# A four-layer graph network: the node stage of its interaction layer rebuilt

### Which function is being tuned?

```python
# third layer; x is split into 128 scalars and 128 vectors of three
pre = irrep_linear(x, W_pre0, b_pre0, W_pre1)          # near rows
n1 = jnp.sqrt(jnp.sum(x1 * x1, axis=-1) / 3.0)
g = silu(concatenate([x0, n1], -1) @ W_g1 + b_g1) @ W_g2 + b_g2
xg = merge_irreps(g[:, :MUL], x1 * g[:, MUL:, None])
x = irrep_linear(xg, W_nd0, b_nd0, W_nd1)              # own rows
self_x = x
...                                                    # edge messages, from pre and x
out = segment_sum(edge_feat, edge_dst, num_segments=1024) + self_x
out = irrep_linear(out, W_o0, b_o0, W_o1) + old_x
# fourth layer
counts = segment_sum(ones_like(src), src, num_segments=1024)
gamma = sums / counts[:, None]
```

### What was edited?

The neighbour counts are summed by VectorE in `gcn`, and eight matmuls there replace 64 products of the node stage. The loads are split into three groups with a semaphore each. The squares, gates and biases go by halves of the nodes; silu is one ScalarE function read from PSUM, and VectorE forms the gated vectors straight from PSUM. The near rows of single blocks are put between the gate products. The own rows are written into `c.sums`, where the edge stage adds its messages; the clearing of `c.sums` and the later addition of `c.own` go away.

```diff
 # gcn
+        by_target = in_block[:].rearrange("p b t -> p (b t)")[:, 0:N]
+        def sum_counts(dve):
+            to = by_target.rearrange("p (b i) -> p b i", i=P)
+            nc.vector.tensor_tensor(to, counts(c, 0, 0, NB), counts(c, 1, 0, NB), ALU.add).then_inc(numbers_summed, 1)
+            for k in range(2, NB):
+                dve.wait_ge(numbers_summed, k - 1)
+                nc.vector.tensor_tensor(to, to, counts(c, k, 0, NB), ALU.add).then_inc(numbers_summed, 1)
 ...  # PE, after the last output product
+                pe.wait_ge(numbers_summed, NB - 1)
+                for b in range(NB):
+                    last = nc.tensor.matmul(ps[3][:, b:b + 1], by_target[:, b * P:b * P + P], c.ones[:, 0:1],
+                                            start=True, stop=True)
+                last.then_inc(numbers_ready, 1)
 ...  # ACT, before root(act)
+                act.wait_ge(numbers_ready, 1)
+                nc.scalar.copy(c.numbers[:], ps[3][:, 0:NB]).then_inc(numbers_out, 1)
 ...  # DVE
                 fold_scores(dve, known)
+                sum_counts(dve)
 # interaction_nodes, PE
-            for b in range(NB):
-                for k in range(NB):
-                    last = nc.tensor.matmul(ps[5][:, b:b + 1], counts(c, k, b), c.ones[:, 0:1], start=(k == 0),
-                                            stop=(k == NB - 1))
-            last.then_inc(numbers_ready, 1)
 ...
-            pe.wait_ge(loaded, all_loaded)
-            pe.wait_ge(numbers_out, 1)
+            pe.wait_ge(front_in, FRONT)
 ...
+            def gate_first(half):
+                pe.wait_ge(norm_ready, half + 1)
+                for o in range(2):
+                    nc.tensor.matmul(ps[2 * o + half][:], w_g[:, 0, 0, o * P:o * P + P], x_t[:, 0, cut_of(half)],
+                                     start=True, stop=False)
+                    nc.tensor.matmul(ps[2 * o + half][:], w_g[:, 0, 1, o * P:o * P + P], length[:, cut_of(half)],
+                                     start=False, stop=True).then_inc(g1_ready, 1)
+            def gate_second(half):
+                if half == 0:
+                    pe.wait_ge(back_in, BACK)
+                pe.wait_ge(hid_ready, 2 * half + 2)
 ...
+            def own_rows_of(b):
+                half = b // FB
+                pe.wait_ge(gate_ready, half + 1)
+                pe.wait_ge(xg_ready, 3 * half + 3)
+                if b < 4:
+                    pe.wait_ge(near_out, NB)
+                else:
+                    pe.wait_ge(table_ready, b - 3)
 ...
+            near_rows_of(0)
+            near_rows_of(1)
+            gate_first(0)
+            near_rows_of(2)
+            gate_first(1)
+            near_rows_of(3)
+            near_rows_of(4)
+            gate_second(0)
+            near_rows_of(5)
+            near_rows_of(6)
+            gate_second(1)
+            near_rows_of(7)
+            for b in range(NB):
+                own_rows_of(b)
 # interaction_nodes, ACT
-                    nc.scalar.activation(expo[:, half, :], ps[u][:], ACT.Exp, bias=b_g_neg[:, o:o + 1],
-                                         scale=-1.0).then_inc(exp_ready, 1)
+                    nc.scalar.activation(hidden[:, o, blocks_of(half), :], blocked(ps[2 * o + half][:]), ACT.Silu,
+                                         bias=b_g[:, 0, o:o + 1]).then_inc(hid_ready, 1)
 ...
+            norm(0)
+            act.wait_ge(front_in, FRONT)
 ...  # p0_t, both halves
+            norm(1)
+            near_out_of(0)
+            near_out_of(1)
+            silu(0)
+            near_out_of(2)
+            silu(1)
+            near_out_of(3)
+            near_out_of(4)
+            near_out_of(5)
+            gate_scalars(0)
+            near_out_of(6)
+            near_out_of(7)
+            gate_scalars(1)
             for b in range(NB):
+                act.wait_ge(self_ready, b + 1)
+                nc.scalar.copy(c.sums[:, b, 1:FB, :], ps[4 + b % 4][:, 0:D - MUL].rearrange("p (f v) -> p f v", v=MUL)) \
+                    .then_inc(table_ready, 1)
 # interaction_nodes, DVE
-                    chain(nc.vector.tensor_scalar(e, e, 1.0, None, ALU.add))
-                    chain(nc.vector.reciprocal(e, e))
 ...
+                for m in range(3):
+                    nc.vector.scalar_tensor_tensor(x_gated[:, m, cut_of(half)], ps[2 + half][:], b_g[:, 1, 1:2],
+                                                   x_t[:, 1 + m, cut_of(half)], ALU.add, ALU.mult).then_inc(xg_ready, 1)
 ...
+            for half in range(2):
+                dve.wait_ge(self_ready, FB * half + FB)
+                nc.vector.tensor_tensor(c.sums[:, blocks_of(half), 0, :], blocked(ps[half][:]),
+                                        b_nd[:].unsqueeze(1).to_broadcast([P, FB, MUL]), ALU.add).then_inc(own_biased, 1)
 # interaction_nodes, SP
-            for b in range(0, NB, 2):
-                sp.wait_ge(table_ready, b + 2)
-                sp.dma_start(rows[:, b:b + 2, X_AT - P1_AT:], c.own[:, b:b + 2, :]).then_inc(stored, 16)
+            for b in range(NB):
+                sp.wait_ge(own_biased, b // FB + 1)
+                sp.wait_ge(table_ready, b + 1)
+                sp.dma_start(rows[:, b, X_AT - P1_AT:].rearrange("p (f v) -> p f v", v=MUL),
+                             c.sums[:, b, :, :]).then_inc(stored, 16)
 # interaction_edges, DVE
-            nc.vector.memset(c.sums, 0.0).then_inc(sums_cleared, 1)
 # interaction_out, DVE
-            for b in range(NB):
-                nc.vector.tensor_tensor(c.sums[:, b, :, :], c.sums[:, b, :, :],
-                                        c.own[:, b, :].rearrange("p (f v) -> p f v", f=FB), ALU.add) \
-                    .then_inc(own_added, 1)
```

More of the change, by code:

```diff
@@ L651, in gcn @@
         "records_step", "record_totals", "record_prefix", "record_counts_out", "supers_known", "places_known"))
+    numbers_summed, numbers_ready, numbers_out = (semaphore(c, n) for n in (
+        "numbers_summed", "numbers_ready", "numbers_out"))
     with ExitStack() as stack:
@@ L1134, in interaction @@
         c.w_2 = sbuf(c, "w_2", [2 * TPS * HID, 4 * MUL], F32, stack)
+        c.sums = c.pair[:, 0:NB * FB, 0, :].rearrange("p (b f) v -> p b f v", f=FB)
         interaction_nodes(c)
-        c.sums = c.pair[:, 0:NB * FB, 0, :].rearrange("p (b f) v -> p b f v", f=FB)
         interaction_edges(c)
@@ L1143, in interaction_nodes @@
     nc = c.nc
-    (loaded, turned, turned_out, step, square_ready, norm_ready, g1_ready, g1_out, act_ready, hid_ready, g2_ready,
-     g_ready, xg_ready, p0_ready, p0_out, near_ready, near_out, self_ready, table_ready, stored, exp_ready) = (
+    (front_in, back_in, late_in, turned, turned_out, step, square_ready, norm_ready, g1_ready, hid_ready, g2_ready,
+     gate_ready, xg_ready, p0_ready, p0_out, near_ready, near_out, self_ready, table_ready, stored) = (
         semaphore(c, "node_" + n) for n in (
[L1147 to L1151, removed]
+            "front_loaded", "back_loaded", "late_loaded", "turned", "turned_out", "step", "square_ready",
+            "norm_ready", "g1_ready", "hidden_ready", "g2_ready", "gate_ready", "gated", "p0_ready", "p0_out",
+            "near_ready", "near_out", "self_ready", "table_ready", "stored"))
+    f1_cleared, first_part, rest_step, own_biased = (semaphore(c, "node_" + n) for n in (
+        "f1_cleared", "first_part", "rest_step", "own_biased"))
     places_turned, places_out, places_made = (semaphore(c, "places_" + n) for n in ("turned", "out", "made"))
+    FRONT, BACK, LATE = 16 * 5, 16 * 6, 16 * 9
     with ExitStack() as stack, nc.Block() as block:
@@ L1166, in interaction_nodes @@
         x_t = sb("x_t4", [P, 4, N])
+        x_gated = sb("x_gated", [P, 3, N])
         length = sb("length", [P, N])
-        hidden, gate = (c.pair[:, n * 2 * NB:(n + 1) * 2 * NB, 0, :].rearrange("p (o b) i -> p o b i", o=2)
-                        for n in range(2))
+        square = sb("square", [P, 2, D])
+        hidden = c.pair[:, NB * FB:NB * FB + 2 * NB, 0, :].rearrange("p (o b) i -> p o b i", o=2)
+        gate = c.pair[:, NB * FB + 2 * NB:NB * FB + 3 * NB, 0, :]
         blocked = lambda ap: ap.rearrange("p (b i) -> p b i", i=P)
-        expo = sb("expo", [P, 2, D])
         p0_t = sb("p0_t", [P, N])
@@ L1182, in _ @@
[L1182 to L1197, removed]
+            ins = lambda name: c.ins["L2_gnn_" + name]
@@ new lines, in _ @@
+            sp.dma_start(w_pre[:, 0, :], ins("W_pre0")).then_inc(front_in, 16)
+            sp.dma_start(b_pre[:], ins("b_pre0").rearrange("(a p) -> p a", p=P), **cols).then_inc(front_in, 16)
+            sp.dma_start(c.w_s1[:], ins("W_s1").rearrange("(a p) h -> p a h", p=P)).then_inc(front_in, 16)
+            sp.dma_start(w_pre[:, 1, :], ins("W_pre1")).then_inc(front_in, 16)
+            sp.dma_start(w_g[:, 0, :, :], ins("W_g1").rearrange("(a p) h -> p a h", p=P)).then_inc(front_in, 16)
+            for n, name in enumerate(("b_g1", "b_g2")):
```

(153 more changed lines are left out.)

32 lines of the change are left out of this document (12 added, 20 removed).

### What does the profiler show before the change?

How to read it: one execution, slowest core, us unless ns; L and a number is a source line. 1 busy time by engine, 2 the same in 40 slices (tenths; PEclk the granted TensorE clock), 3 DMA queues, 4 the chain that set the end, 5 groups by cost and what they waited for, 6 DMA issues and landing times. The chain is left out here.

```text
span 1540.5 us, 22563 instructions
## 1 busy us (share of the span) xinstructions
PE 1389.5 (90%) x6840; PEld 827.7 (54%) x6850; DVE 1134.6 (74%) x2016; ACT 779.7 (51%) x1997; POOL 711.1 (46%) x752
## 2 busy tenths in 40 slices
PE   5589899899997989999787699999999999985998
PEld 3245587644443568999784444444444444433443
DVE  8976588771307379999725599999999999996023
ACT  2155355300000269888614288787878788861100
POOL 0000299537760056000004588888888888840000
PEclk9889999999998889898858899999999999997999
DMA  8992000100000302300011544445444544401001
GB/s 234 57 171 92 1 1 1 46 9 16 15 15 0 110 11 42 49 1 1 1 37 41 188 155 150 143 145 154 146 141 151 153 144 142 150 25 45 18 14 41
DMA packets 96901, 117.82 MB, mean 76 GB/s; under 512 B 50057, under 2 KB 78153, under 8 KB 96785
## 3 DMA queue, kind: packets, MB, share of 16 engines
q1 hardware_dynamic: 80433, 44.83, 15.8%
q0 software_dynamic: 16352, 71.55, 15.0%
HBM read 96.02 MB, written 11.55 MB: 70 GB/s over the span
## 5 line engine op out<-in xcount | busy, mean ns | idle before, releaser
L637 POOL DMA_INDIRECT records<-recs,place_i x136 | 143.2, 1053 | 134.0 <-POOLq L871 55.3
L431 POOL TENSOR_SCALAR hot_i<-iota_row,il 128x128 f32<-128x128 bf16 x125 | 108.0, 881 | 179.1 <-DVE il L453 172.2
L1437 POOL DMA_INDIRECT far<-far_rows,far_node x150 | 167.3, 1115 | 44.4 <-issue 24.5
L1043 PE MATMUL sum_ps<-wx,early_weights 128*128 128x65 f32 x1024 | 138.1, 294 | 12.2 <-DVE early_weights L1075 12.2
L1043 PEld LDWEIGHTS sum_ps<-wx,early_weights 128*128 128x128 f32 x1024 | 135.9, 214 | 13.8 <-DVE early_weights L1075 13.8
L1585 ACT ACTIVATE far<-far,recs 128x128 f32<-128x128 f32 x450 | 138.6, 386 | 0.0
L367 PE MATMUL perm_ps<-hot_high,hot_low 128*128 128x400 f32 x272 | 97.4, 522 | 21.3 <-ACT hot_high L237 21.3
L747 PE MATMUL gcn_ps<-pair,hs 128*128 128x512 f32 x256 | 112.0, 600 | 3.2 <-DVE hs L815 3.2
L1482 PE MATMUL near_ps<-near_parts,hot_t 128*128 x450 | 88.1, 333 | 10.7 <-DVE hot_t L1614 10.6
L1574 ACT ACTIVATE pair<-f_ps,recs 128x256 f32<-128x256 f32 x150 | 72.1, 481 | 50.5 <-PE s_ps L1518 50.5
L530 PE MATMUL built_ps<-hot_i,hot_j 128*128 128x256 f32 x400 | 94.4, 379 | 0.0
(11 more groups left out here) (337 smaller groups left out, 3254.2 us busy)
## 6 DMA issues: line engine op xcount, KB each, us to landing
pair<-zeros SPq DMA_DIRECT2D x1, 8576.0 KB
places<-local_rows SPq DMA_DIRECT2D x75, 64.0 KB, 3.8
s_all<-s_rows SPq DMA_DIRECT2D x8, 512.0 KB, 8.2
records<-empty_record SPq DMA_DIRECT2D x1, 2925.0 KB, 63.0
far<-far_rows,far_node POOLq DMA_INDIRECT x150, 4.7
recs<-in_edge_attr SPq DMA_DIRECT2D x1, 2176.0 KB, 26.7
records<-recs,place_i POOLq DMA_INDIRECT x136, 2.2
w_gcn<-in_L_gnn_W_gcn SPq DMA_DIRECT2D x2, 1024.0 KB, 7.7
```

The costliest lines, as they stand in the source:

```text
L431: nc.gpsimd.tensor_scalar(hot_i[:, g % 2, k, 1, :], c.iota_row[:], il[:, t + k:t + k + 1], None, ALU.is_equal).then_inc(hot_i_ready, 1)
L637: c.nc.gpsimd.indirect_dma_start(c.rows[:, :], bass.IndirectOffsetOnAxis(ap=c.place_i[:, t:t + 1], axis=0), c.recs[:, t, :], None).then_in ...
L1043: last = nc.tensor.matmul(sum_ps[b % 2][:, h // 4, at:at + DH + 1], prob_t[:, n % PS, k, :], wx[:, k, h, :], start=(k == 0), stop=(k == NB ...
L1437: nc.gpsimd.indirect_dma_start(far[:, u % UNROLL, k, :], None, c.far[:, :], bass.IndirectOffsetOnAxis(ap=far_node[:, t:t + 1], axis=0)) \
```

### How fast was the old version?

| what | value |
|---|---|
| median of 3 runs | 1547.77 us (1546.6 to 1549.2) |
| profiled execution, span | 1540.5 us |
| PE busy | 1389.5 us (90%) |
| DVE busy | 1134.6 us (74%) |
| ACT busy | 779.7 us (51%) |
| POOL busy | 711.1 us (46%) |
| first work of the node stage | 774.5 us |
| first work of the edge stage | 861.4 us |

### Faster or slower?

The kernel now needs 2.6% less time.

The kernel with the change takes 1507.03 us, the median of four runs (1505.08 to 1509.60), beside 1547.18 us before on the same chip. The ratio is 0.9739, with a 95% interval from 0.9725 to 0.9753: about 40 us less. The prediction was 1508 us.

What follows compares the result with a forecast made beforehand. TensorE's own work was taken to bound the node stage: 33 us from about 782.4 plus 4 us, then a 3 us tail, gaining 39 us; about 1 us more elsewhere gave 1508 us, range 1502 to 1517 us.

Steps and rivals of the forecast that it cites:

- 39 us had been forecast: Node stage: the edge stage starts near 822 in place of 861.41, 39 us gained.
- the additions in the graph convolution: Graph convolution: seven VectorE additions, some 9 us, fit into its 34.50 us of idle time and count as free.
- the slow pace behind the counting: Node stage before: the first useful product starts only at 806.88, at a slow pace after 25.03 us of counting.
- what TensorE still has to do: Node stage from about 782.4: products 2 to 4 us, near blocks 9, gate layers 14, own blocks 7; 33 us.
- TensorE bounds the stage afterwards: Node stage after the change: TensorE itself is the bound, with 33 us of work and 4 us added.
- the forecast's worst case: Low clock in TensorE's node work (30 us), silu table reloads, unhidden counting sums: about 1556 us; slower by over 0.2%: 0.02.
- Two terms of the sum: Node stage: TensorE's work ends near 819; the last own rows then take about 3 us before the edge stage.
- TensorE's end: Node stage: TensorE's work starts at about 782.4 and ends near 819.
- 33 us and 4 us for waits and a low clock: Node stage: 33 us of TensorE work, plus 4 us for waits at seams and a clock still low at first.
- The tail from the last product to the start of the edge stage: End of node stage: last own rows are biased, stored and landed in about 3 us; edge stage starts near 822.
- The last microsecond: Additions dropped ahead of the last turn and the cleared sums together give about 1 us more.

### Why was the prediction right, and where its steps were off?

The time was forecast as 1508 us and measured as 1507.0 us. The main cause stands. Before the change the node stage was a chain of waits with 25 us of counting in front; after it TensorE works through the stage with 2.2 us of waits. The stage fell from 86.9 to 47.4 us, by 39.5 us, and 39 us had been forecast. In the two traces the first product behind the turning of x comes 25.6 us earlier in the stage. The stretch from there to the last product is 16.4 us shorter: some 10 us of waits are gone, and the same products keep TensorE busy for 6.0 us less at a granted clock of 1.00 in place of 0.85. The way from the last product to the edge stage is 2.4 us longer.

**The counting.** The forecast took 25 us of one-column products out of the stage and held the additions in the graph convolution to be free. The first was so: with the counting put back into the changed kernel it took 1533.4 us, 26.4 us more. In the trace of that kernel the stage is 30.0 us longer, as the products behind the counting also take 5.0 us more at a lower clock. The forecast named the slow pace behind the counting, but the 5.0 us are in none of its terms by themselves. The additions took 8.8 us out of 34.5 us of idle time of VectorE. They were free to within about 1 us: the wait for TensorE around them ended 0.9 us later than before in the changed kernel, and 0.1 us earlier with the counting alone moved. The forecast did not take the 25 us as the gain; it summed up what TensorE still has to do, and that was needed: with the counting moved alone the kernel before became only 14.9 us faster. In that kernel TensorE waited 7.11 us for the last of the loads, then 3.86 us for the root of the squares, waits that the counting had covered. The rest of the change without the moved counting was worth 13.7 to 13.9 us (1533.4 us beside 1547.2 and 1547.3 us). Both parts alone come to less than 29 us and together they gave 40 us. The missing 11 us fit the 11.0 us of those two waits, which would go when what runs in parallel with the counting becomes shorter too; no run shortened the loads and the root by themselves.

**TensorE bounds the stage afterwards.** This was forecast, and it held: its waits between the turning of x and its last product come to 2.2 us. Hence 25 us of products put back cost all of their time, and putting the near rows in one piece, not between the gate products, cost nothing (1506.6 us). Silu as one function of ScalarE was worth 8.1 us in the changed kernel: with Exp and reciprocal again it took 1515.1 us. The Trainium skill ("ScalarE: Activation LUTs", section "What ACT_TABLE_LOAD costs") gives about 1283 ns for a table load, and with a drain 2.66 us for a switch to another set. The trace agrees on the load, 1.28 us, and shows no drain: ScalarE's copy ahead of the load ends at 792.18, the load starts at 792.24, and silu starts at 793.54. There is one such load in this stage, before and after, and in the changed kernel both roots stand ahead of silu. The reloads that the forecast's worst case counted with did not come. That case was also too dear in its sum: 30 us of low clock and 9 us of additions on top of 1508 us make 1547 us, and the 9 us left to 1556 us would be seven loads of 1.28 us. Once the counting has moved, the rest of the change is worth 25.4 us (1532.4 to 1507.0 us). Beside the 8.1 us of silu, some 17 us belong to the split loads, the halves, the gated vectors formed from PSUM and the smaller steps; no run separated these.

**Two terms of the sum were off and made up for each other.** TensorE's end was forecast at 819 on the scale of the trace before, 44.5 us after the start of the stage. It came at 40.8 us, as the work began 1.1 us earlier than assumed and then took 34.0 us, where 33 us and 4 us for waits and a low clock had been set: the clock was at its higher level from the first products on. The tail from the last product to the start of the edge stage was forecast as 3 us and took 6.5 us. Eight stores were issued one after the other over 6.1 us, and four of them could not start before the last bias; the 3 us are about what the landing behind the last issue took alone (3.2 us). That the stage came out within 0.5 us of the forecast is luck in part, and so is the whole time within 1 us, as the two traces leave 7 us of the measured gain without a place.

**The last microsecond was wrong in its parts.** The forecast gave 1 us for two things together: the additions of the own rows that the output stage no longer makes, and the clear of the sums that the edge stage no longer starts with. The additions gave 2 us (from the last addition of the edge stage to the first output row, 7.6 us before and 5.6 us after). The dropped clear gave nothing, and the edge stage started up more slowly: it took 37.2 us to its first addition of sums, 34.1 us before. With a clear of about the same length put back this was 34.2 us. The kernel then took 1506.2 us beside 1508.6 us for the changed kernel on the same chip, a difference that lies within their intervals, so a loss in the whole time is not shown. The clear had run while the first gathers were on their way: in the kernel before VectorE still waited 2.2 us for gathered rows after it.

### What carries over to other kernels?

Taking the longest step out of a chain pays only down to the next chain that ran beside it, here 14.9 of 25 us, so forecast what is left to do on the engine that will bound the stage, and not the length of what goes away. Look for idle time of another engine in an earlier stage: 25 us of one-column products became 8.8 us of additions in a wait of 34.5 us, and eight products of 1.84 us together. An operation that lies in the shadow of a transfer can be free, and taking it out pulled TensorE's first work forward into a gap here, 3 us at the start of the edge stage: look at the start of the next stage after such a change.

### What did the runs show of the hardware?

The counting kept TensorE busy by its records, 6.00 of 6.00 and 7.00 of 7.00 us, and the granted clock fell all the same, to 0.67 and then to 0.50. A record took 0.196 us on average (25.03 us for the 128 records of 64 products), and 0.115 us where the sixteen one-column records of the changed kernel run behind full products in the graph convolution (1.84 us). So the counting ran slower than such records can, and the products behind it did too: four records of 512 columns took 3.75 us after it and 1.98 us without it. With the counting put back into the changed kernel the products behind it, from the first to the last, took 39.0 us in place of 34.0 us; the granted clock was 0.50 to 0.53 for the first 12 us of them.

After a wait of 3.41 us in the changed kernel with Exp and reciprocal put back, the granted clock of TensorE was 0.50, and the next eight records of 512 columns took 6.70 us in place of 3.60 us. There a wait of 3.4 us cost 3.1 us more behind it.
